# A vision tower on one core: the side-pixel buffer laid out step by step instead of token by token

**Profiler page.** The page is one execution under the profiler, slowest core; times in us unless marked ns, Lnnn a source line. Parts: engine busy times, 40 slices in busy tenths (PEclk is TensorE's granted clock), DMA queues, the critical chain, the costliest instruction groups (busy, mean ns, idle before and its releaser), DMA issues.

```text
span 5047.1 us, 103003 instructions
## 1 busy us (share of the span) xinstructions
PE 4688.2 (93%) x28684; PEld 3950.2 (78%) x28684; DVE 4873.5 (97%) x25009; ACT 3028.8 (60%) x8460; POOL 2866.8 (57%) x4758
## 2 busy tenths in 40 slices
PE   5899999999999999999999999999999999999995
PEld 4787887887787888887888788878878878878873
DVE  2899999999999999999999999999999999999996
ACT  2466566566566566566566565665665665665653
POOL 2555655655655655655655555556555556556553
PEclk7999999999999999999999999999999999999996
DMA  3111111112112112112112112112211211211100
GB/s 81 24 29 24 27 28 25 27 24 29 27 22 31 27 22 31 27 23 30 27 23 30 27 23 29 28 23 29 29 23 27 30 22 27 31 23 27 29 16 3
DMA packets 322675, 136.39 MB, mean 27 GB/s; under 512 B 222383, under 2 KB 321621, under 8 KB 321877
## 3 DMA queue, kind: packets, MB, share of 16 engines
q1 hardware_dynamic: 322100, 129.80, 17.6%
HBM read 81.53 MB, written 9.63 MB: 18 GB/s over the span
## 4 chain that ended last, share of the span: by engine, by line
DVE 50%; PE 34%; issue 6%; POOL 5%; ACT 4%; SPq 0%; DMA 0%; POOLq 0%; DVEq 0%; ACTq 0%
DVE sc L1199 24%; DVE m L1194 21%; PE TOKB L345 11%; PE PROJ L378 3%; DVE z L1220 3%; PE AVB L456 3%; PE S L429 2%; PE PROJ L398 2%; PE PTB L441 2%; PE S L424 2%; PE PROJ L387 1%; PE PROJ L411 1%; ACT x_side L671 1%; PE TOKB L354 1%; DVE bn L1141 1%
## 5 line engine op out<-in xcount | busy, mean ns | idle before, releaser
L1199 DVE MATCH_REPLACE8 sc<-m,sc 128x196 f32<-128x196 f32 (+1 forms) x7296 | 2438.4, 337 | 0.0
L1194 DVE MAX8 m<-sc 128x8 f32<-128x196 f32 (+1 forms) x7296 | 2206.7, 341 | 48.3 <-ACT xs L728 48.3
L998 POOL TENSOR_TENSOR xs<-xs,se 128x392 f32<-128x392 f32 x576 | 586.5, 1018 | 1051.0 <-ACT xs L728 1051.0
L735 ACT ACTIVATE z<-z,mn 128x196 f32<-128x196 f32 (+1 forms) x1216 | 547.0, 455 | 443.9 <-DVE mn L1220 441.1
L345 PE MATMUL TOKB<-w_tok,x_side 128*98 128x193 f32 x3072 | 673.9, 373 | 0.0
L1005 POOL TENSOR_TENSOR rv<-rs,mone 128x2 f32<-128x2 f32 (+1 forms) x640 | 446.1, 697 | 396.3 <-ACT z L735 396.3
L345 PEld LDWEIGHTS TOKB<-w_tok,x_side 128*98 128x98 f32 x3072 | 649.5, 307 | 4.3
L378 PE MATMUL PROJ<-xnT,w_qkv 96*128 96x196 f32 x3072 | 604.4, 350 | 3.0 <-ACT xnT L698 0.8
L345 PE MATMUL TOKB<-w_tok,xw 128*98 128x193 f32 x3072 | 564.3, 337 | 29.4 <-DVE w_tok L1121 20.0
L1008 POOL TENSOR_SCALAR z<-z,rv 128x196 f32<-128x196 f32 (+1 forms) x1216 | 542.3, 457 | 63.6
L345 PEld LDWEIGHTS TOKB<-w_tok,xw 128*98 128x98 f32 x3072 | 538.2, 254 | 39.8 <-DVE w_tok L1121 20.3
(11 more groups left out here) (164 smaller groups left out, 7809.3 us busy)
## 6 DMA issues: line engine op xcount, KB each, us to landing
xw<-in_x SPq DMA_DIRECT2D x384, 182.0 KB
qz<-qT SPq DMA_DIRECT2D x768, 48.0 KB, 2.1
out_tokens<-o SPq DMA_DIRECT2D x64, 147.0 KB
xw<-in_x SPq DMA_DIRECT2D x384, 7.0 KB
w_tok<-in_wcorner SPq DMA_DIRECT2D x1, 2304.0 KB
ql<-qT SPq DMA_DIRECT2D x128, 6.0 KB, 1.9
w_qkv<-in_wqkv SPq DMA_DIRECT2D x1, 1728.0 KB
xq<-in_wcenter SPq DMA_DIRECT2D x1, 1152.0 KB
```

The costliest lines, as they stand in the source:

```text
L735: last = A(z[i][0:rows, j, :], z[i][0:rows, j, :], ACT.Exp, bias=mn[i][0:rows, j:j + 1], scale=-1.0, accum_out=rs[i][0:rows, j:j + 1])
L998: ins = P.tensor_tensor(t[:], t[:], m_, ALU.add)
L1194: V.max(top[0:rows, t, :], t_sc[0:rows, j, :]).then_inc(steps, 1)
L1199: V.match_replace(out=t_sc[0:rows, j, :], in_to_replace=top[0:rows, t, :], in_values=t_sc[0:rows, j, :], imm_value=-BIG).then_inc(steps, 1)
```

**Starting point.**

| | before |
|---|---|
| timed, median of 3 | 5019.86 us |
| the profiled execution's own time | 5048.98 us |
| its span | 5047.1 us |
| VectorE busy | 4873.5 us (97%) |
| TensorE matmuls busy | 4688.2 us (93%) |
| TensorE weight loads busy | 3950.2 us (78%) |
| ScalarE busy | 3028.8 us (60%) |
| GpSimd busy | 2866.8 us (57%) |
| mean granted TensorE clock | 0.968 of full speed |

**Task.**

```python
def _L0_tok_ref(x, ln_gamma, ln_beta, W, b):
    shifts = ((1, -1, 1, -1), (-1, 1, -1, 1), (-1, 1, 1, -1), (1, -1, -1, 1))
    parts = [x] + [_shift2d(x, HALF * s[2], HALF * s[0]) for s in shifts]
    xc = jnp.concatenate(parts, axis=1)
    ...
    patches = patches.transpose(0, 2, 4, 3, 5, 1).reshape(B, h * w, p * p * C5)
    mu = patches.mean(axis=-1, keepdims=True)
    var = patches.var(axis=-1, keepdims=True)
    xn = (patches - mu) * jax.lax.rsqrt(var + LN_EPS) * ln_gamma + ln_beta
    return jnp.einsum('bnp,dp->bnd', xn, W) + b
...
h = _L0_tok_ref(x, L0_tok_ln_gamma, L0_tok_ln_beta, L0_tok_W, L0_tok_b)
h = h + _L0_attn_ref(_layernorm(h, axis=-1), L0_attn_w_qkv, L0_attn_scale, L0_attn_w_out, L0_attn_b_out)
h = h + _L0_ffn_ref(_layernorm(h, axis=-1), ...)
```

**Modification.**

`x_side` turns from [row, column, step] into [step, row, column]. The 98 numbers that a side step loads as its stationary operand lie side by side instead of 12 numbers (48 bytes) apart. The copies that fill the buffer keep their order of work and their sizes; what they write with neighbouring steps side by side before is written 196 numbers (784 bytes) apart after.

```diff
-        xs_ = sb("x_side", [128, GRID, GRID, INNER_STEPS])
+        xs_ = sb("x_side", [128, INNER_STEPS, GRID, GRID])
...
-                        toks = xs_[:, h0:h1, :, i - INNER_STEPS].rearrange("k a b -> k (a b)")
+                        toks = xs_[:, i - INNER_STEPS, h0:h1, :].rearrange("k a b -> k (a b)")
                     mm(tok_view[:, ic, 0:DIM + 1], toks, w_tok[:, i, :], start=(i == 0), stop=(i == STEPS - 1))
...
                 for c in range(CH):
-                    nc.scalar.copy(xs_[KWIN:128, :, 0:GRID - 1, c * QCOL:(c + 1) * QCOL],
+                    nc.scalar.copy(xs_[KWIN:128, c * QCOL:(c + 1) * QCOL, :, 0:GRID - 1].rearrange("k t a w -> k a w t"),
                                    own[c * WIN:(c + 1) * WIN, :, 1:GRID, QCOL:HALF])
...
-                nc.scalar.copy(xs_[0:KWIN, :, 1:GRID, 0:HALF], own[0:KWIN, :, 0:GRID - 1, HALF:PATCH])
+                nc.scalar.copy(xs_[0:KWIN, 0:HALF, :, 1:GRID].rearrange("k t a w -> k a w t"), own[0:KWIN, :, 0:GRID - 1, HALF:PATCH])
...
-                nc.scalar.copy(xs_[0:KWIN, :, 0:GRID - 1, HALF:INNER_STEPS], own[0:KWIN, :, 1:GRID, 0:QCOL]).then_inc(sides, 1)
+                nc.scalar.copy(xs_[0:KWIN, HALF:INNER_STEPS, :, 0:GRID - 1].rearrange("k t a w -> k a w t"), own[0:KWIN, :, 1:GRID, 0:QCOL]).then_inc(sides, 1)
```

**Forecast.** The prediction took VectorE to bound the kernel. Removing 18.6 us of its waits plus 2 us in the start-up, about 20 us off 5019.86 us, gave 5000 us, between 4987 and 5019.

**Effect.** The edit cost 7.7% of the run time.

The changed kernel takes 5406.36 us (median of 4, 5405.18 to 5418.56) against 5021.55 us for the kernel before on the same chip: a ratio of 1.0774, 95% interval 1.0755 to 1.0793, or 385 us more. The kernel before took 5015 to 5023 us beside this result and a median of 5055 us beside the experiments, where one of its 21 runs took 5025.58 us (mean clock 0.975) and the others 5050 to 5060 us (0.964 to 0.970). So the experiments are compared by their ratio to the kernel before on the same chip and, where a difference is small, also held against this spread.

A forecast was written before the change was run, and what follows sets the result against it.

The forecast's parts named there:

- the side matmuls would come down from 207 to about 163 ns each: TensorE's 48 side matmuls per image: 44 ns less each, 2.1 us an image, some 134 us of TensorE time in all.
- the five ScalarE copies keep their lengths: Copies filling `x_side` on ScalarE, 4.6 us an image: expected to stay as long despite scattered writes.
- ScalarE has room: On ScalarE: room for the scattered writes of the five copies, 4.6 us an image, which should keep their lengths.
- The strongest way to a slower kernel: ScalarE copies double, a quarter of the added 4.6 us shows per image: 5070 us; slower by over 0.2% given 0.08.
- VectorE bounds the kernel: From 250 to 4900 us VectorE stood still only 18.6 us, in 28 waits of at most 0.8 us.
- the 18.6 us of VectorE's waits: VectorE's waits for the next image's token sums, 250 to 4900 us; nearly all should go as sums come up to 2 us earlier.
- what TensorE saves beyond them is idle time of no cost: Beyond VectorE's waits, the other 110 us or so of TensorE's saving become its own idle time, hidden behind VectorE.
- the forecast 20 us: Whole-kernel gain: 18.6 us of VectorE's waits plus 2 us in the start-up, about 20 us off 5019.86 us.

**Why the prediction was wrong.**

It forecast 5000 us, faster; the kernel came out at 5406.36 us, 7.7% slower. The main cause is that the five ScalarE copies that fill `x_side` grew from 4.60 to 8.67 us an image, at two places of ScalarE's program behind which TensorE waits for results: those waits grew by 3.8 us an image, and TensorE's clock fell behind them.

- **That the side matmuls would come down from 207 to about 163 ns each: right.** Their weight loads fell from 309 to 165 ns, the length of a load from neighbouring numbers, and 24 of them with what follows now start 3.94 us apart, 164 ns each.
- **That the five ScalarE copies keep their lengths although they now write 784 bytes apart: wrong, and this is the main cause.** They went from 4.60 to 8.67 us an image. With the new writes and the old reads the kernel took 5606 us, 10.9% over the kernel before; with the old writes and the new reads 5088 us, 0.7% over it. The rows of these copies in the kernel before told their length but not what it hung on: both their sides ran over 4 or 8 neighbouring numbers. A copy in the other order, which writes 13 neighbours and reads 64 bytes apart, took 2.741 us against 2.854, so one side without neighbours is enough. By the Trainium skill, "Advanced Engine Details and Errata", section "Memory Cachelines", SBUF delivers full speed only where following accesses fall on the same line of 16 bytes, with at least two hits on a line; the traces agree for these copies, which double as soon as one side has no neighbours.
- **That ScalarE has room: wrong in the sense used.** It was busy 60% of the span, but it works in program order, and these copies stand at two places ahead of results that TensorE waits for once per image. Adding 4.24 us of ordinary copies per image at the same places, with nothing else changed, took the kernel from 5055 to 5512 us. That the place decides is read from the traces; no run moved the copies elsewhere. The strongest way to a slower kernel, as the prediction told it (the writes double the copies, and a quarter of the added 4.6 us shows as later token sums or scores), had the right cause with a price of 5070 us. Nearly all of it showed (TensorE's two stalls grew by 3.8 us an image, with 4.07 us of longer copies), and the clock then doubled it. With that, "VectorE bounds the kernel", true before (50% of the chain of work that ended last, TensorE 34%), no longer held: after the change VectorE had 5% of that chain, TensorE 54% and ScalarE 20%.
- **The clock was left out.** Behind each stall TensorE ran for a while at the lower granted clock (mean 0.76 and 0.53 in the 7 and 11 us there): the matmuls of the mean attention scores took 5.82 us instead of 4.22, the experts' output with the transposes among it 6.76 instead of 4.24. With 21 matmuls per image added that nothing reads, TensorE was kept busy through most of the two stalls, and the kernel fell from 5406 to 5239 us, half of the loss. The Trainium skill, "TensorE: Matmul & The Clock Gate", section "A second HAM failure mode: psum-queue depth-cycling", tells of a kernel whose frequent short idles between groups of matmuls let the clock go up and down, at a cost in throughput; this trace agrees, with 1.00 in the stretch ahead of the stalls and 0.53 behind the second.
- **That the reads alone would win the 18.6 us of VectorE's waits, and what TensorE saves beyond them is idle time of no cost: wrong.** With the new reads and the old writes the kernel was 0.67% slower: TensorE came early and waited 80.5 us in all for attention probabilities from ScalarE (14.5 us before), the mean clock fell from 0.968 to 0.952, and VectorE's waits grew to 46 us. With the saved time spent on repeated matmuls these became 14.2 us, 0.971 and 9.8 us, and the kernel took 0.23% less than the kernel before, which is inside that kernel's own spread. So even with copies as short as before, this change would not have brought the forecast 20 us.

**What to carry to other kernels.**

A layout has a writer and a reader: before turning a buffer for the one, look at the strides that the other gets, and price its instructions anew where a run of neighbours becomes single numbers. For an engine that is half idle, look not at its busy share but at what stands behind the grown instruction in its program order, and at who waits there. And a TensorE that is nearly but not quite the bottleneck can pay for idle time in clock: the added stalls cost about twice their length here (3.8 us and 4.1 us of slower matmuls behind them), and shorter TensorE work under a bottleneck that stayed as long cost 0.67%.

**What the runs showed of the hardware.**

- A ScalarE copy of 32-bit numbers between parts of SBUF took 0.84 ns per number with runs of at least 4 neighbours on both sides (1410 ns for 1456 against 799 for 728) and 1.90 ns with single numbers written 784 bytes apart (2854 against 1472). Single numbers read 64 bytes apart with neighbouring writes came to 1.77 to 1.78 ns (2741 against 1456 ns, or 1443).
- A weight load of 128x98 took 165 ns from neighbouring numbers, 309 ns at 48 bytes from number to number (the old `x_side`), and only 253 ns at 64 bytes (`xw`). The larger stride was the cheaper one here.
- With two idle stretches of 3.1 and 2.4 us in each image of 82 us, 19% of the span was at the lower clock; with most of both filled by matmuls (mean clock 0.955) it was 9%.
